# A mixture-of-experts layer behind cumulative attention: the dispatch reordered, and the last gathers tied to the tiles in use

## The chip, the cores and the metric

The kernel runs on one core of a Trainium2 chip. The metric is the device time of one execution in microseconds, as the median of several runs.

## The reference

Two residual blocks on x of 2 x 512 tokens by 256 features, all in f32. The first is attention without a score matrix (cumulative sums over the tokens), the second a mixture of 16 experts, of which each token takes two, with one shared expert that every token takes.

```
x = x + layernorm(attention(layernorm(x)))
x = x + layernorm(ffn(layernorm(x)))

# ffn
logits = xt @ Wr.T + bias                 # 1024 x 16
topk_val, topk_idx = top_k(softmax(logits), 2);  w = topk_val / (sum(topk_val) + 1e-9)
y[t,e] = (silu(xt @ Wg[e]) * (xt @ Wu[e])) @ Wd[e]
routed = sum over the two chosen e of w * y[t,e]
shared = silu(xt @ sWg) * (xt @ sWu) @ sWd
return routed + shared
```

For the reference's own inputs the 2048 choices fall on the 16 experts as 86, 222, 159, 47, 77, 193, 76, 18, 50, 101, 197, 102, 110, 82, 392 and 136. Each expert's share rounded up to whole tiles of 128 rows makes 24 tiles. For other inputs it can be anything from 16 to 31.

## The kernel before, in words

It is written engine by engine: each engine's block is a list of instructions in the order of the code, with semaphores between the engines. Nothing else sets an order, so an instruction that waits holds up all behind it on its engine. The DMA queue of SyncE (SP) and that of GpSimd (POOL) are two such lists.

Until about 50 us attention runs, and the experts' gate and up weights are split into a high and a low part (`w_hi`, `w_lo`). Then:

- **Router.** TensorE (PE) turns the attention rows (`att_transposed`, L421) and x (`x_transposed`, L432) and multiplies both by the router's weights (`token_logits`, L440). ScalarE (ACT) copies the turned x out of PSUM (`x_features`, L641), adds up the squares of the rows (L619) and normalises them into `rows` (`normalise`, L633), which SP writes to `normed` in HBM (L307). VectorE (DVE) adds the two logits (L975), picks two experts per token and counts where each choice goes (L984 to L1021).
- **Slots.** Every choice gets a row in one of 32 tiles of 128 rows; a tile belongs to one expert. To find which token stands in which slot, DVE, POOL and ACT make one-hot tables (`tile_hot` L1012, `pos_hot` L1018, `tile_hi` L1149, `tile_lo` L760), PE multiplies them (L569), and DVE turns the sums into `token_of` (L1024, L1025). Slots without a choice hold token 0.
- **Shared expert.** PE turns the normalised rows (`rows_turned`, L520), multiplies them (`shared_half`, L529), ACT and DVE gate them (L652, L918), PE applies the down weights (`shared_rows`, L538), and ACT copies the result to `y_shared` (`shared_out`, L657). `b` is the half of the tokens (512 each).
- **Routed loop.** The 32 tiles are taken in 16 pairs, p = 0 to 15. POOL gathers each tile's rows from `normed` with an indirect DMA (L1159, two for a pair, a ring of four pairs). PE turns them (`turn`, L467), DVE and ACT split them into `xh` and `xl`, PE multiplies (`gate_up`, L481), turns (`turn_act`, L491) and applies the down weights (`down`, L502); the even pairs' results are copied out by DVE (`y_even`, L940) and the odd pairs' by ACT (`y_odd`, L724) to `y_tiles`, and SP writes them to `y_slots` in HBM (`store`, L312). All 16 pairs run, whether or not any token is in them.
- **Combination.** For eight groups of 128 tokens POOL gathers from `y_slots` the row of the first and of the second choice (L1168, 16 indirect DMAs, `y_choice`). DVE adds the first to the shared part (L1063) and the second to that (L1071), takes the statistics (L1058), and the last layernorm and residual follow in three groups of tokens (3, 3 and 2).

The wait ahead of the last gathers asks for every store of each of the ring's four slots:

```
            for u in range(RING):
                g.wait_ge(y_out[u], 16 * (PAIRS - FIRST) // RING)
```

`keep_warm` (L384) are matmuls whose results nobody reads.

## Time and profile before

| | |
|---|---|
| median of 3 runs | 170.52 us (169.11 to 170.73) |
| the profiled execution | 170.46 us, of which 168.7 us is the span from first to last instruction |
| busy share of the span | PE 75%, DVE 59%, ACT 47%, POOL 50% |
| mean granted TensorE clock | 0.88 |
| chain that ended last, by engine | PE 58%, POOL 12%, DVE 12%, DMA 7%, issue 6%, ACT 3% |

All rows are of this one execution. The 1.8 us between its time and its span lie outside the trace. A start in a row is counted from the first instruction; `x8` is a number of records; what stands in brackets is how long the engine was idle before, and what ended it. An f32 matmul leaves two records, a transpose one.

### The profile page before, as it was taken

The numbers are of one execution on the slowest core, as the hardware profiler recorded it, in microseconds if no ns is written. First come the engines' busy times: TensorE is split into PE (matmuls) and PEld (weight loads), VectorE is DVE, ScalarE is ACT, GpSimd is POOL, SyncE is SP. The second block draws the span as 40 slices with busy tenths as digits, with TensorE's granted clock in tenths as the row PEclk, the third lists the DMA queues.
The fourth block names the chain that finished last, engine by engine and source line by source line (L and its number), as shares of the span: only waits on it lengthen the run. The fifth ranks groups of instructions, "written<-read, shape, count | busy, mean of one in ns | idle before, by whom it ended". The sixth has DMA issues, their size and how long they took to land.

```text
span 168.7 us, 2431 instructions
## 1 busy us (share of the span) xinstructions
PE 127.2 (75%) x671; PEld 90.6 (54%) x672; DVE 98.9 (59%) x258; ACT 79.3 (47%) x166; POOL 84.9 (50%) x96
## 2 busy tenths in 40 slices
PE   4899999999969999978898999999999800000000
PEld 1376444434459976535568999998998600000000
DVE  1866585999998829653433535535444321568763
ACT  3064947774833736662534455465455450022141
POOL 7203694999790000032777777777200007777750
PEclk9999999999999655999999999999999985555555
DMA  4992535079800002310343466679986252336313
GB/s 143 300 390 107 186 96 157 14 211 309 299 9 0 6 0 79 106 64 0 93 98 111 109 181 205 173 171 108 130 134 231 93 170 73 114 93 181 99 54 133
DMA packets 15242, 22.05 MB, mean 131 GB/s; under 512 B 1664, under 2 KB 11008, under 8 KB 15232
## 3 DMA queue, kind: packets, MB, share of 16 engines
q1 hardware_dynamic: 12928, 15.63, 28.1%
q0 software_dynamic: 2304, 6.29, 18.4%
q8 instruction: 5, 0.08, 0.2%
q14 instruction: 5, 0.04, 0.1%
HBM read 15.63 MB, written 6.29 MB: 130 GB/s over the span
## 4 chain that ended last, share of the span: by engine, by line
PE 58%; POOL 12%; DVE 12%; DMA 7%; issue 6%; ACT 3%; SPq 0%; DVEq 0%; POOLq 0%
PE bank L481 12%; PE bank L344 10%; PE bank L502 8%; PE bank L440 6%; POOL h_feat L1168 5%; POOL m_feat L1168 4%; PE bank L467 4%; POOL s_feat L1159 3%; DVE p_feat L890 3%; PE bank L384 3%; PE bank L353 2%; PE bank L529 2%; PE bank L363 2%; PE bank L491 2%; DMA s_feat<-normed,token_of 2%
## 5 line engine op out<-in xcount | busy, mean ns | idle before, releaser
L1159 POOL DMA_INDIRECT s_feat<-normed,token_of x32 | 30.7, 961 | 15.2 <-issue 8.8
L923 DVE TENSOR_TENSOR xl<-bank,xh 128x512 fp32r<-128x512 f32 x16 | 11.1, 691 | 22.5 <-ACT xh L699 22.5
L344 PE MATMUL bank<-h_feat,w_attn 128*128 128x512 f32 x48 | 21.3, 592 | 0.0
L1168 POOL DMA_INDIRECT h_feat<-y_slots,slot_of x8 | 8.0, 1005 | 21.9 <-DMA y_slots<-p_feat 19.8
L481 PE MATMUL bank<-w_hi,xh 128*128 x62 | 17.5, 305 | 0.0
L502 PE MATMUL bank<-w_down,act_rows 128*128 x62 | 16.4, 388 | 0.6 <-ACT act_rows L714 0.5
L481 PE MATMUL bank<-w_lo,xh 128*128 x62 | 16.2, 282 | 0.0
L344 PEld LDWEIGHTS bank<-h_feat,w_attn 128*128 128x128 f32 x48 | 9.0, 190 | 11.0 <-issue 10.5
L1118 POOL TENSOR_TENSOR w_lo<-w_stage,w_hi 128x512 fp32r<-128x512 f32 x8 | 10.0, 1269 | 8.6 <-DVE rows L833 8.1
L384 PE MATMUL bank<-ones_bf 128*128 128x512 bf16 x36 | 12.0, 492 | 2.8 <-POOL earlier L1096 2.1
L481 PE MATMUL bank<-w_hi,xl 128*128 x62 | 12.4, 281 | 0.0
L610 ACT ACTIVATE ln_t<-ln_t 128x4 f32<-128x4 f32 (+3 forms) x6 | 1.2, 204 | 23.7 <-DVE ln_t L817 23.7
L1149 POOL TENSOR_TENSOR w_stage<-e_feat,idx_f 128x512 bf16<-128x512 f32 x1 | 1.6, 1574 | 21.4 <-DVE e_feat L1012 21.4
L502 PEld LDWEIGHTS bank<-w_down,act_rows 128*128 128x128 f32 x62 | 10.6, 189 | 2.3 <-issue 1.2
L481 PEld LDWEIGHTS bank<-w_lo,xh 128*128 128x128 f32 x62 | 11.8, 190 | 0.0
L481 PEld LDWEIGHTS bank<-w_hi,xh 128*128 128x128 f32 x62 | 11.7, 188 | 0.1
L699 ACT ACTIVATE xh<-bank 128x512 fp32r<-128x512 f32 x16 | 9.6, 598 | 4.2 <-PE bank L467 3.6
L714 ACT ACTIVATE act_rows<-bank 128x256 f32<-128x256 f32 x16 | 6.1, 383 | 10.8 <-PE bank L491 10.8
L706 ACT ACTIVATE w_attn<-bank 128x256 f32<-128x256 f32 x16 | 6.1, 383 | 10.2 <-PE bank L481 10.2
L1118 POOL TENSOR_TENSOR w_lo<-rows,w_hi 128x512 fp32r<-128x512 f32 x8 | 10.0, 1272 | 0.9 <-ACT w_hi L665 0.9
L467 PE MATMUL bank<-ident,s_feat 128*128 128x128 f32 x64 | 9.8, 275 | 0.8 <-DMA s_feat<-normed,token_of 0.8
L930 DVE TENSOR_TENSOR w_attn<-w_attn,bank 128x256 f32<-128x256 f32 x16 | 6.7, 421 | 6.0 <-ACT w_attn L706 5.9
(161 smaller groups left out, 287.6 us busy)
## 6 DMA issues: line engine op xcount, KB each, us to landing
y_slots<-p_feat SPq DMA_DIRECT2D x16, 256.0 KB, 2.7
w_down<-expert_w SPq DMA_DIRECT2D x1, 2176.0 KB, 11.4
w_stage<-expert_w SPq DMA_DIRECT2D x8, 256.0 KB, 3.6
rows<-expert_w SPq DMA_DIRECT2D x8, 256.0 KB, 3.1
x_tok<-x SPq DMA_DIRECT2D x4, 256.0 KB, 3.8
w_attn<-attn_w SPq DMA_DIRECT2D x2, 512.0 KB, 6.6
normed<-rows SPq DMA_DIRECT2D x2, 512.0 KB, 3.0
out<-e_feat SPq DMA_DIRECT2D x2, 384.0 KB, 2.5
```

The source lines that it names most:

```text
L344: last = pe.matmul(att_bank(pair, oc)[:], w[:, ic, oc * P:(oc + 1) * P], src[:, ic, b * S:(b + 1) * S], start=ic == 0, stop=ic == C - 1)
L384: pe.matmul(unused[:], ones_bf[:], warm_rows, start=True, stop=True)
L440: last = pe.matmul(dst[:, j * E:(j + 1) * E], src[:, c, j * P:(j + 1) * P], wr_centred[:, c, :], start=c == 0, stop=c == C - 1)
L467: last = pe.transpose(bank[2 + par][:, (t * C + c) * P:(t * C + c + 1) * P], x_tiles[:, u, t, c * P:(c + 1) * P], ident[:])
L481: last = pe.matmul(dst, a[:, u, t, c, :], w[:, bass.ds(experts[t], 1), c * GU:(c + 1) * GU], start=n == 0, stop=n == len(parts) - 1)
L502: last = pe.matmul(dst, act_rows[:, par, t, :], w_down[:, bass.ds(experts[t], 1), :], start=True, stop=True)
L699: act.activation(xh[:, u].rearrange("p t c s -> p (t c s)"), bank[2 + par][:], ACT.Copy).then_inc(hi_done, 1)
L923: v.tensor_tensor(xl[:, u].rearrange("p t c s -> p (t c s)"), bank[2 + par][:], xh[:, u].rearrange("p t c s -> p (t c s)").bitcast(F32), A ...
L930: v.tensor_tensor(act_t[:, par], silu_t[:, par], bank[4 + par][:].rearrange("p (t g) -> p t g", t=2)[:, :, P:GU], ALU.mult).then_inc(act_d ...
L1118: g.tensor_tensor(w_lo[:, e], stages[plan[n][0]], w_hi[:, e].bitcast(F32), ALU.subtract).then_inc(w_lo_pool, 1)
L1159: g.indirect_dma_start(out=x_tiles[:, p % RING, t], out_offset=None, in_=normed, in_offset=bass.IndirectOffsetOnAxis(token_of[:, m:m + 1], ...
L1168: g.indirect_dma_start(out=y_choice[k][:, j], out_offset=None, in_=y_slots, in_offset=bass.IndirectOffsetOnAxis(slot_of[:, k, j:j + 1], 0) ...
```

## The change

**Order on the router's stretch.** The logits of the attention rows of b = 0 are multiplied before those of b = 1 are turned; x is turned in four units of (b, feature half) instead of two of b, the fourth into the bank that the first has left.

**Order in the dispatch.** ACT's `tile_lo` stands ahead of `xn_features(1)` and of the shared expert's silu, whose table load is behind it too; PE's token matmuls stand ahead of the shared expert's second half; DVE's `shared_gated(0)` stands behind `token_of`. The two exponentials of the gate weights (ACT) and the five instructions that make the weights (DVE) move from behind the loop to the dispatch.

**Half of the shared down matmuls** (b = 1) move behind PE's loop. Their result stays in PSUM banks 4 and 5, from where DVE's first addition reads it; the copies by ACT fall away, and PE waits for two of them instead of four. Its gated input moves to a part of `e_feat`.

**The wait ahead of the last gathers.** DVE counts for each of the ring's slots how many pairs have a tile in use (`used`, three small instructions). POOL loads the four counts into registers, waits for so many stores of each slot, writes a word behind each wait, and waits for the four words. With 24 tiles in use that is three stores of each slot: pairs 0 to 11.

**Around it.** SP writes 2 MB of zeros over the last 16 tiles of `y_slots`, ahead of the two writes to `normed` on the same queue; the stores of pairs 8 to 15 are written out behind a wait for that, those of 0 to 7 stay in a loop. The copy of pair 14 goes from DVE to ACT.

```
-        XT_BANKS, XNT_BANKS = [(2, 3), (6, 7)], [(0, 1), (4, 5)]
-        GATE_BANK, UP_BANK, Y_BANKS = [2, 7], [6, 0], [1, 4, 5, 6]
+        XT_UNITS = [(b, c) for b in range(B) for c in range(C)]
+        XT_BANKS, XNT_BANKS = [2, 6, 7, 2], [(0, 1), (4, 5)]
+        GATE_BANK, UP_BANK, Y_BANKS = [2, 7], [6, 0], [1, 4, 4, 5]
...
             sp.dma_start(w_down[:], expert_w[:, :, C * GU:]).then_inc(down_in, 16)
+            sp.wait_ge(zeros_ready, 1)
+            unused = y_slots.rearrange("(m p) d -> p m d", p=P)[:, 2 * ALWAYS_USED:]
+            sp.dma_start(unused, zeros[:].rearrange("p (o d) -> p o d", o=1).to_broadcast([P, TILES - 2 * ALWAYS_USED, D])).then_inc(y_zeroed, 16)
             for b in range(B):
                 sp.wait_ge(xn_ready, (b + 1) * JB)
...
             att_transposed(0, 0)
+            token_logits(att_logits, e_feat, 0)
+            att_transposed(1, 2)
             x_transposed(0)
-            att_transposed(1, 2)
             x_transposed(1)
+            x_transposed(2)
+            pe.wait_ge(xT_ready, 1)
+            x_transposed(3)
+            token_logits(att_logits, e_feat, 1)
             pe.wait_ge(xT_ready, C)
-            token_logits(att_logits, e_feat, 0)
-            token_logits(att_logits, e_feat, 1)
             token_logits(x_logits, x_feat, 0)
...
             rows_turned(1)
-            shared_half(1, GATE_BANK[1], 0, shared_gate)
 
             pe.wait_ge(tile_lo_ready, 1)
             pe.wait_ge(tile_hi_ready, 1)
...
             last.then_inc(token_psum, 1)
+            shared_half(1, GATE_BANK[1], 0, shared_gate)
             shared_half(1, UP_BANK[1], 1, shared_up)
             pe.wait_ge(down_in, 16)
             shared_rows(0)
-            shared_rows(1)
-
-            pe.wait_ge(shared_y, NJ // 2)
+
+            pe.wait_ge(shared_ready, B)
+            pe.wait_ge(shared_y, JB // 2)
             pe.wait_ge(w_lo_pool, E - N_DVE)
...
             routed_steps(pe, STEPS_BEFORE, step, STEPS_AFTER)
+            shared_rows(1)
...
             normalise(0)
+            act.wait_ge(logits_ready, 2)
+            act.activation(exp_e, diff_e, ACT.Exp).then_inc(exp_ready, 1)
+            act.activation(rs[:, 4], rs[:, 6], ACT.Exp).then_inc(exp_ready, 1)
             xn_features(0)
             normalise(1)
-            xn_features(1)
-            shared_silu_of(0)
             act.wait_ge(w_lo_pool, E - N_DVE)
             act.wait_ge(tile_hot_ready, 1)
             act.activation(tile_lo, tile_hot, ACT.Copy, scale=tok_lo).then_inc(tile_lo_ready, 1)
+            xn_features(1)
+            shared_silu_of(0)
             shared_silu_of(1)
...
+            chain(v.tensor_scalar(used[:], tile_no[0:1].rearrange("p (i u t) -> p u i t", u=RING, t=2)[:, :, :, 0], before[0:1, E:E + 1], None,
+                                  ALU.is_lt))
+            chain(v.tensor_reduce(used_sum[:], used[:], AX_X, ALU.add))
+            v.tensor_scalar(used_i[:], used_sum[:], 16.0, None, ALU.mult).then_inc(used_ready, 1)
...
             g.wait_ge(slot_ready, 1)
+            g.wait_ge(used_ready, 1)
+            stored = [g.value_load(used_i[0:1, u:u + 1], min_val=16 * MIN_STORED, max_val=16 * PER_SLOT) for u in range(RING)]
             for u in range(RING):
-                g.wait_ge(y_out[u], 16 * (PAIRS - FIRST) // RING)
+                g.wait_ge(y_out[u], stored[u])
+                g.tensor_tensor(all_stored[:, u:u + 1], used[:, u, 0:1], used[:, u, 0:1], ALU.add).then_inc(used_stored, 1)
+            g.wait_ge(used_stored, RING)
```

PE between the last projection and the logits, before: `e_feat` holds the attention rows, `h_feat` the turned x.

```order
L421 MATMUL bank<-ident,e_feat 128x128 x8
L432 MATMUL bank<-ident,x_tok 128x128 x8
L421 MATMUL bank<-ident,e_feat 128x128 x8
L432 MATMUL bank<-ident,x_tok 128x128 x8
L440 MATMUL bank<-wr_centred,e_feat 128x16 x16
L440 MATMUL bank<-wr_centred,h_feat 128x16 x16
```

The same place on PE now.

```order
L437 MATMUL bank<-ident,e_feat 128x128 x8
L455 MATMUL bank<-wr_centred,e_feat 128x16 x8
L437 MATMUL bank<-ident,e_feat 128x128 x8
L447 MATMUL bank<-ident,x_tok 128x128 x16
L455 MATMUL bank<-wr_centred,e_feat 128x16 x8
L455 MATMUL bank<-wr_centred,h_feat 128x16 x16
```

Half of the attention logits have moved up between the two groups of attention transposes, and all 16 transposes of x stand behind the second group.

ACT from the first half of the normalised rows to the shared expert's second silu, before: `w_stage` is written by `tile_lo`, `m_feat` by `xn_features`, `w_attn` by the silu.

```order
L633 ACTIVATE rows<-x_tok,ln_t 128x256 x4
L647 ACTIVATE m_feat<-bank 128x512 x2
L633 ACTIVATE rows<-x_tok,ln_t 128x256 x4
L647 ACTIVATE m_feat<-bank 128x512 x2
L652 ACT_TABLE_LOAD
L652 ACTIVATE w_attn<-bank 128x512
L760 ACTIVATE w_stage<-e_feat,idx_f 128x16x32
L652 ACTIVATE w_attn<-bank 128x512
```

The same stretch of ACT now; L777 and L778 are the exponentials.

```order
L654 ACTIVATE rows<-x_tok,ln_t 128x256 x4
L777 ACTIVATE w_attn<-w_attn 128x128
L778 ACTIVATE w_attn<-w_attn 128x8
L668 ACTIVATE m_feat<-bank 128x512 x2
L654 ACTIVATE rows<-x_tok,ln_t 128x256 x4
L783 ACTIVATE w_stage<-e_feat,idx_f 128x16x32
L668 ACTIVATE m_feat<-bank 128x512 x2
L673 ACT_TABLE_LOAD
L673 ACTIVATE w_attn<-bank 128x512
L673 ACTIVATE e_feat<-bank 128x512
```

`tile_lo` has moved ahead of three instructions and a table load, and two exponentials stand in front of the first `xn_features`.

POOL from the last of the rows' gathers to the first of the results' gathers, now; before, the first row below was followed directly by the last two.

```order
L1194 DMA s_feat<-normed,token_of 128x256 x32
L1200 TENSOR_LOAD used_i
L1200 ISA x2
L1200 TENSOR_LOAD used_i
L1200 ISA x2
L1200 TENSOR_LOAD used_i
L1200 ISA x2
L1200 TENSOR_LOAD used_i
L1200 ISA x2
L1203 TENSOR_TENSOR all_stored<-used 1x1 x4
L1207 DMA h_feat<-y_slots,slot_of 128x256
L1207 DMA m_feat<-y_slots,slot_of 128x256
```

Four register loads and four one-word additions, each behind the wait for its slot's stores, have come between.

## Rows read from the trace of the kernel before

**Rows 1.** Chain that ended last, from the last store on (start, us, what).

```profile
135.93 2.34 DMA y_slots<-p_feat
138.34 0.75 issue
139.09 0.94 POOL h_feat L1168
...
158.55 2.87 DMA m_feat<-y_slots,slot_of
```

**Rows 2.** The same chain, through the dispatch to the routed loop.

```profile
76.61 1.20 PE bank L569 x16
...
79.14 1.17 POOL s_feat L1159
...
85.86 3.27 DMA s_feat<-normed,token_of
```

**Rows 3.** Timeline around pair 11's copy, engine by engine.

```profile
128.48 0.59 ACT L724 ACTIVATE p_feat<-bank 128x512 f32<-128x512 f32 x1
129.24 0.37 SPq L312 DMA_DIRECT2D y_slots<-p_feat  x1
```

**Rows 4.** DMA issues at 129 to 131 us (count, KB, us to landing).

```profile
y_slots<-p_feat SPq DMA_DIRECT2D x1, 256.0 KB, 2.1
```

**Rows 5.** Timeline of the dispatch, all engines (the last row: behind the loop).

```profile
71.02 0.69 DVE L1012 TENSOR_TENSOR e_feat<-w_attn,idx_f 128x512 f32<-128x512 f32 x1
71.83 2.15 DVE L1018 TENSOR_TENSOR w_stage<-pos_nos,pos_of 128x1024 bf16<-128x1024 bf16 x2
71.85 1.57 POOL L1149 TENSOR_TENSOR w_stage<-e_feat,idx_f 128x512 bf16<-128x512 f32 x1 [21.38 <-DVE e_feat L1012]
72.95 1.08 ACT L647 ACTIVATE m_feat<-bank 128x512 f32<-128x512 f32 x2 [2.93 <-PE bank L520]
75.84 0.71 ACT L760 ACTIVATE w_stage<-e_feat,idx_f 128x512 bf16<-128x512 f32 x1
77.62 1.96 PE L529 MATMUL bank<-m_feat,w_shared 128*128 128x512 f32 x4
79.42 3.62 PE L538 MATMUL bank<-w_down,w_attn 128*128 128x256 f32 x16
83.73 1.04 PE L384 MATMUL bank<-ones_bf 128*128 128x512 bf16 x4 [0.69 <-ACT q_feat L657]
...
89.17 0.66 PE L467 MATMUL bank<-ident,s_feat 128*128 128x128 f32 x4 [0.76 <-DMA s_feat<-normed,token_of]
...
136.84 0.31 ACT L780 ACTIVATE w_attn<-w_attn 128x128 f32<-128x128 f32 x1
```

**Rows 6.** Timeline of the router's stretch, all engines.

```profile
47.95 1.04 PE L432 MATMUL bank<-ident,x_tok 128*128 128x128 f32 x8
50.26 1.09 PE L421 MATMUL bank<-ident,e_feat 128*128 128x128 f32 x8 [1.27 <-DVE e_feat L897]
52.06 3.64 PE L440 MATMUL bank<-wr_centred,e_feat 128*128 128x16 f32 x32
55.56 6.23 PE L440 MATMUL bank<-wr_centred,h_feat 128*128 128x16 f32 x32
60.50 0.21 ACT L627 ACTIVATE ln_t<-ln_t 128x8 f32<-128x8 f32 x1
61.82 0.29 DVE L975 TENSOR_TENSOR p_feat<-bank,ln_t 128x128 f32<-128x128 f32 x1 [3.46 <-PE bank L440]
```

**Rows 7.** Busy time by stretch (us; PE, PEld, DVE, ACT, POOL, then clock, DMA).

```profile
52.00:55.50 3.50, 3.50 (x35) 3.50 (x32) 2.78 (x18) 1.50 (x4) 0.00 (x0) 1.00 0.00 0
56.50:61.80 5.30, 5.30 (x26) 5.23 (x27) 1.86 (x5) 4.15 (x18) 0.00 (x0) 0.50 0.00 2
```

**Rows 8.** DMA issues of the page (KB each, median us to landing).

```profile
w_down<-expert_w SPq DMA_DIRECT2D x1, 2176.0 KB, 11.4
normed<-rows SPq DMA_DIRECT2D x2, 512.0 KB, 3.0
```

More of the change, by code:

```diff
@@ L107, in block_kernel @@
         x_feat, xn_feat = h_feat, m_feat
-        shared_act = [w_attn[:, n].rearrange("p c d -> p (c d)") for n in range(B)]
+        shared_act = [w_attn[:, 0].rearrange("p c d -> p (c d)"), e_feat[:, 1, 0:S]]
         total = s_feat[:].rearrange("p c (j d) -> p (c j) d", d=D)
@@ L140, in block_kernel @@
         token_f = w_attn[:, 2, 0, 4 * TILES + 2 * E:5 * TILES + 2 * E]
+        PER_SLOT = PAIRS // RING
+        MIN_STORED = ((K * T) // P + 1) // 2 // RING
+        used = sb("used", [1, RING, PER_SLOT])
+        used_sum = sb("used_sum", [1, RING])
+        used_i = sb("used_i", [1, RING], I32)
+        all_stored = sb("all_stored", [1, RING])
+        zeros = sb("zeros", [P, D])
+        ALWAYS_USED = RING * MIN_STORED
         tile_e_i = sb("tile_e_i", [1, TILES], I32)
@@ L313, in store @@
                              .rearrange("o p t d -> (o p) t d"), y_tiles[:, p % RING]).then_inc(y_out[p % RING], 16)
-            with sp.Fori(0, (PAIRS - FIRST) // RING, 1) as i:
+            with sp.Fori(0, ALWAYS_USED // RING, 1) as i:
                 for u in range(RING):
                     store(FIRST + u, i * RING)
+            sp.wait_ge(y_zeroed, 16)
+            for p in range(ALWAYS_USED, PAIRS):
+                store(p)
             for o, a in enumerate(OUT_GROUPS):
@@ L424, in att_transposed, with x_transposed @@
                         last.then_inc(aT_psum, 1)
-            def x_transposed(b):
-                pe.wait_ge(a_ready, (b + 1) * C)
+            def x_transposed(n):
+                b, c = XT_UNITS[n]
                 for j in range(JB):
                     pe.wait_ge(x_in[2 * b + j // (JB // 2)], 16)
-                    for c in range(C):
-                        last = pe.transpose(bank[XT_BANKS[b][c]][:, j * P:(j + 1) * P],
-                                            x_tok[:, b * JB + j, c * P:(c + 1) * P], ident[:])
+                    last = pe.transpose(bank[XT_BANKS[n]][:, j * P:(j + 1) * P],
+                                        x_tok[:, b * JB + j, c * P:(c + 1) * P], ident[:])
                 last.then_inc(xT_psum, 1)
@@ L634, in normalise, with x_features @@
                                    scale=ln_t[:, N_FFN, 5, j:j + 1]).then_inc(xn_ready, 1)
-            def x_features(b):
+            def x_features(n):
+                b, c = XT_UNITS[n]
                 act.wait_ge(v_psum, B * C)
-                act.wait_ge(xT_psum, b + 1)
-                for c in range(C):
-                    act.activation(x_feat[:, c, b * S:(b + 1) * S], bank[XT_BANKS[b][c]][:], ACT.Copy).then_inc(xT_ready, 1)
+                act.wait_ge(xT_psum, n + 1)
+                act.activation(x_feat[:, c, b * S:(b + 1) * S], bank[XT_BANKS[n]][:], ACT.Copy).then_inc(xT_ready, 1)
             def xn_features(b):
@@ L716, in y_odd @@
             def y_odd(p, i=0):
-                if p % 2 == 0:
+                if p % 2 == 0 and p != PAIRS - 2:
                     return
@@ L745, in _ @@
             split_hi(12, E)
-            x_features(0)
-            x_features(1)
+            for n in range(3):
+                x_features(n)
             roots(ATT_NORM)
+            x_features(3)
             act.wait_ge(w_lo_pool, 1 + max(n for n in range(E) if plan[n][0] >= N_OWN))
@@ L760, in _ @@
             act.activation(tile_lo, tile_hot, ACT.Copy, scale=tok_lo).then_inc(tile_lo_ready, 1)
+            xn_features(1)
+            shared_silu_of(0)
             shared_silu_of(1)
-            for n in range(NJ // 2):
+            for n in range(JB // 2):
                 shared_out(n)
@@ L959, in _ @@
             refine(ATT_NORM)
-            v.wait_ge(xT_psum, B)
+            v.wait_ge(xT_psum, B * C)
             add_attention(0)
@@ L1043, in _, with shared_part @@
             routed_steps(v, STEPS_BEFORE, step, STEPS_AFTER)
[L1046 to L1054 removed]
+            v.wait_ge(gates_ready, 1)
+            v.wait_ge(shared_y, JB // 2)
+            def shared_part(j):
+                if j < JB:
+                    return y_shared[:, j]
+                v.wait_ge(shared_down, j // 2 + 1)
+                return bank[Y_BANKS[j // 2]][:, (j % 2) * D:(j % 2 + 1) * D]
             def sum_statistics(j):
@@ L1111, in _ @@
             g.memset(squares_sum[:], 0.0).then_inc(consts3, 1)
+            g.memset(zeros[:], 0.0).then_inc(zeros_ready, 1)
             pool_experts = taken_by(POOL)
```

47 lines of the change are left out of this document (24 added, 23 removed).

## The prediction

> **What bounds the kernel now.** I read the page's chain by engine first, then the chain in order of time from its end backwards, then the timelines of the two places that the change touches. PE leads the chain, but its end is a row of 16 gathers that POOL issues one behind the other: the first starts at 139.09, the last at 158.55, so 19.5 us, and from the last one's start to the end of the span (168.7) it is 10.15 us more [rows 1]. What releases the first is the store of pair 15, issued at 135.93 and landed 2.34 later. So whatever lets the first gather start earlier moves everything behind it.
>
> Further back the loop is PE's, and its start is set by data: POOL issues the rows' gathers from 79.14 on, and the one that starts at 85.86 lands 3.27 later, at 89.13, where PE, idle for 0.76 us, takes it up [rows 2, 5]. The gathers wait for `token_of`, that for the 16 records of L569 at 76.61, and those for `tile_lo` on ACT, which began only at 75.84, behind other work of ACT [rows 2, 5]. Before that the chain goes through PE's logits: DVE stands idle for 3.46 us until they end at 61.8 [rows 6].
>
> All times below are on the clock of the trace of before; a term is what its place moves by, and the terms add up, since each place waits for the one ahead of it.
>
> **Part one, the wait ahead of the last gathers.** With 24 tiles in use the counts are three stores of each slot, and the last of these is pair 11's. ACT copies the odd pairs; the copy at 128.48 is pair 11's (two more follow), SP issues its store at 129.24 [rows 3], and it lands 2.1 us later, at 131.34 [rows 4]. From landing to the first gather it took 0.75 plus some 0.1 before [rows 1], and I keep that. New between them is one addition of one word and a second wait; the register loads and the three other additions are done while POOL waits. No row has such a pair of steps. It can't cost less than nothing, and the nearest row for the upper end is POOL's way from a semaphore to its gather, 0.75 [rows 1]. I take 0.3, nearer to the low end, since an addition needs no descriptors. The first gather then starts at 131.34 + 0.8 + 0.3 = 132.4 instead of 139.09: **6.7 us**, between 6.2 and 7.0.
>
> What is late next? DVE needs gate weights (moved ahead), shared parts and gathers. The b = 1 half of the shared down is half of the 16 records of 3.62 us, so 1.8 us behind PE's last matmul [rows 5]; it is needed with the ninth gather, eight of the fifteen steps that make the 19.5 us, so 10 us, behind the first, so it costs nothing; without that cover it would cost its 1.8 us. Reading it from PSUM and not from SBUF touches four additions that wait for a gather anyway. Pair 14's copy on ACT, and the stores of pairs 12 to 15, are waited for by nobody any more; they share the DMA engines with the first gathers, which delays their landing, not POOL's pace. The tail goes on at POOL's pace.
>
> **Part two, the dispatch.** In the new order ACT can run `tile_lo` right behind `tile_hot`, whose last word is out at 71.02 + 0.69 = 71.71 [rows 5]. Is ACT free then? It was idle for 2.93 us up to 72.95, so from 70.02. The exponentials now stand ahead of `xn_features(0)` and so of `normalise(1)`; the first of them takes 0.31 [rows 5], the second, on a sixteenth of the elements, no more, and they wait for DVE's differences. I put that at 0.9 us of delay, up to 1.7 would be free. So `tile_lo` ends at about 72.5, POOL's `tile_hi` at 71.85 + 1.57 = 73.42, DVE's two halves of `pos_hot` at 72.9 and 73.98 [rows 5]. The token matmuls need 1.20 us for 16 [rows 2]: the first eight from 73.45, the last eight from 74.05, to 74.65 instead of 77.81. DVE's reduction no longer meets the shared expert's gating in front of it. **3.1 us** for `token_of` and for every gather behind it.
>
> Two things could take that back. The second write to `normed` is delayed with `normalise(1)`: ACT's end at 70.9, about 0.4 to issue, and 3.0 to land [rows 8] make 74.3; `token_of` comes at 75.1, so 0.8 us is left. And PE must be at the loop's start in time: 74.65 + 2 x 1.96 for the second shared half, 1.8 for the first half of the shared down, 0.7 for ACT's copy, which PE also waited for before (0.69), makes 81.1 for the warming matmuls that began at 83.73 [rows 5]. That is 2.6 us earlier, 0.5 less than the data. Before, PE stood idle for 0.76 us ahead of 89.17, so it still arrives in time, but barely. The low end of this term is 2.6.
>
> The gate weights' five instructions and three for the counts on DVE lie behind `token_of`, and ahead of what PE needs at 80.4; they are as small as the 128x8 ones of any layernorm, and they end before. The loop itself has the same instructions on PE.
>
> **Part three, the router's stretch.** PE's order changes around an idle time of 1.27 us ahead of 50.26, when DVE's second half of the attention rows comes [rows 6]. Before, 8 transposes of x (1.04 us) stood in it, now 16 of the 64 logit records do, which take 16 x 3.64 / 32 = 1.82 us: 48.1 to 49.9. From 50.26 on, PE now has 8 + 16 transposes, to 53.2, then 16 records to 55.05, then the 32 with x, which began at 55.56. So 0.5 us at the high clock. But these last 32 did not run at one clock: 6.23 us for 32 is 0.195 each, against 0.114 for the 32 before, and the granted clock was 1.00 (2.4 GHz) at 52 to 55.5 and 0.50 (1.2 GHz) at 56.5 to 61.8 [rows 6, 7]. If it falls at the same moment, 0.5 us at the high clock is worth 0.5 x 0.195 / 0.114 = **0.9 us** at the low one.
>
> **The sum.** 6.7 + 3.1 + 0.9 = 10.7 us off the profiled execution's 170.46 gives 159.8. Its time is 0.06 below the median, so nothing is added.
>
> At nothing I cost the 2 MB of zeros: issued behind `w_down`, whose 2176 KB landed after 11.4 us [rows 8], at a time when the queue has nothing else; at 52 to 62 us the DMA engines moved nothing [rows 7]. At `w_down`'s pace they take 10.7 us of that hole.
>
> **The rivals.**
>
> The clock stays at 2.4 GHz through the logits. The logits end at 55.05 + 3.65 = 58.7. DVE then waits for ACT's root of the squares, there at 60.71 [rows 6], where before it went on from the two additions at about 62.6. Part three is 1.9 and the time **158.8**. For it: fewer idle moments on PE ahead of the logits. Against it: the same 64 thin records fill the stretch.
>
> The clock falls before the attention logits of b = 1. In the trace PE kept 2.4 GHz through the transposes and the first 32 logit records, and lost it after these [rows 6, 7]; now 24 transposes stand in one piece ahead of 48 such records. At 0.195 each from 53.2 on these end at 62.6, 0.8 us later than before. Part three is -0.8 and the time **161.5**. The Trainium skill (TensorE: Matmul & The Clock Gate, section Part 4: PE-mode transpose) says that a transpose doesn't count as PE being busy in the way a matmul does. By that rule this rival is the likelier one; the trace neither bears it out nor denies it, since the clock stayed up through 16 transposes after 50.26.
>
> The count doesn't shorten the wait, because it comes out as four for each slot. Part one is gone: 170.46 - 4.0 = **166.5**. Against it: `used` compares the first tile of each pair with the sum of all experts' tiles, 24.
>
> It ends slower than before: the zeros block `normed`. They stand ahead of it on SP's queue, and each partition's one row is read 16 times over. At `w_down`'s pace they are through by 60. `normed` is late from the point where they last beyond some 70 us; above 12 us more than that, the gain is eaten. At four times `w_down`'s price per byte, 43 us from about 48, the rows land near 94 and not 74.3, 19 us behind `token_of`: 159.8 + 19 = **179**. Nothing in the trace asks such a price of a write: 512 KB of `normed` land in 3.0 [rows 8].
>
> **How the numbers follow.** Forecast 0.66, clock up 0.12, clock down early 0.12, no shorter wait 0.03, slower by the zeros 0.03, and 0.04 for a cost that I don't see, on either side of 166. The ends of the forecast's own terms (6.2 to 7.0, 2.6 to 3.2, and for part three 0.4 to 1.4, by when the clock falls) give 158.9 to 161.3. The range takes in both cases of the clock with some of these ends: 158.2 to 162.6. A measurement of this kernel tells about 1% from no change. Faster by more needs 168.8 or less: all cases but the last ones, 0.94; within 1% 0.02; slower 0.04.
>
> **What would show it.** The first of the last gathers starts about 10.7 us earlier, near 128.4 on its own clock, and right behind pair 11's store, not pair 15's; the 16 gathers still take 19 to 20 us. The token matmuls end near 73.7, with `pos_hot` as what they wait for and not `tile_lo`, and the first of the rows' gathers starts near 75.1. The logits end near 60.9, and the granted clock falls near 56. I am wrong if POOL's loads and waits put more than a microsecond between store and gather, if DVE can't keep POOL's pace in the tail, or if PE comes to the loop later than the data.

## The result, and the profile after

The changed kernel takes 157.77 us (median; 157.58 to 158.58), the kernel before beside it 169.81 us: ratio 0.929, 95% interval 0.923 to 0.935. The prediction said 159.8, and 158.2 for its lower end; it was 2.0 us too high, and 0.4 us outside its range. On two other chips the changed kernel's medians were 158.20 and 158.64. The profiled execution of after took 158.58, of which 156.8 is the span: it is the slowest of its set, 0.8 above the median, and itself within the predicted range. Ratios here leave disturbed runs out (among them one of 229.19 us of the run g1 below), medians don't.

The page of after: the chain by engine, the clock in 40 slices, three DMA issues.

```profile
PEclk9999999999999975999999999999999999755555
...
PE 31%; POOL 25%; DVE 18%; DMA 12%; issue 10%; ACT 2%; DVEq 0%; ACTq 0%; POOLq 0%
...
w_down<-expert_w SPq DMA_DIRECT2D x1, 2176.0 KB, 12.2
...
y_slots<-zeros SPq DMA_DIRECT2D x1, 2048.0 KB, 16.8
...
normed<-rows SPq DMA_DIRECT2D x2, 512.0 KB, 2.9
```

PE's share of the chain has fallen from 58 to 31%, POOL's has risen from 12 to 25: the chain now goes through the rows' gathers too. The zeros hold nothing up in this trace. They are issued at 37.59, right behind `w_down` and not after it has landed, and land 16.8 later, at 54.4; the first write to `normed` is issued at 63.95. `w_down` lands 0.8 later than in [rows 8] and isn't used before 75.67, and the rows of `normed` land as they did.

The chain of after, from the token matmuls to the last row of POOL's gathers.

```profile
71.27 1.06 PE bank L588 x16
72.35 0.23 DVE w_attn L1045
72.61 0.19 DVE token_of L1046
72.84 0.81 issue
73.65 1.18 POOL s_feat L1194
...
110.41 9.25 DMA s_feat<-normed,token_of
...
119.70 0.66 PE bank L485 x4
...
124.28 0.60 ACT p_feat L745
124.89 2.13 DMA y_slots<-p_feat
127.02 0.07 issue
127.09 0.20 POOL all_stored L1203
127.28 0.26 issue
127.54 0.96 POOL h_feat L1207
...
141.44 4.15 DMA m_feat<-y_slots,slot_of
```

The first of the last gathers starts at 127.54 instead of 139.09 [rows 1], behind the store of pair 11 (ACT's copy at 124.28) and not of pair 15. From the store's landing it is 0.07 to the word, 0.20 for the word, and 0.26 to the gather.

Timeline of after, from x's transposes to PE's first wait in the loop.

```profile
50.32 1.09 PE L437 MATMUL bank<-ident,e_feat 128*128 128x128 f32 x8 [0.45 <-DVE e_feat L919]
51.25 2.00 PE L447 MATMUL bank<-ident,x_tok 128*128 128x128 f32 x16
53.09 1.86 PE L455 MATMUL bank<-wr_centred,e_feat 128*128 128x16 f32 x16
54.79 5.36 PE L455 MATMUL bank<-wr_centred,h_feat 128*128 128x16 f32 x32
60.19 0.29 DVE L997 TENSOR_TENSOR p_feat<-bank,ln_t 128x128 f32<-128x128 f32 x1 [1.77 <-PE bank L455]
63.61 1.04 PE L538 MATMUL bank<-ident,rows 128*128 128x128 f32 x8
65.57 0.22 PE L569 MATMUL bank<-chosen,earlier 128*128 128x128 bf16 x1
69.39 0.72 ACT L783 ACTIVATE w_stage<-e_feat,idx_f 128x512 bf16<-128x512 f32 x1 [0.37 <-DVE e_feat L1034]
69.42 2.15 DVE L1040 TENSOR_TENSOR w_stage<-pos_nos,pos_of 128x1024 bf16<-128x1024 bf16 x2
83.99 0.66 PE L485 MATMUL bank<-ident,s_feat 128*128 128x128 f32 x4 [1.03 <-DMA s_feat<-normed,token_of]
```

`tile_lo` (L783) now follows `tile_hot` at once, and the token matmuls end with `pos_hot` (L1040). DVE waits 1.77 for the logits instead of 3.46 [rows 6].

Busy time by stretch of before (first fence; a stretch not shown yet) and of after. The number ahead of the last two is the granted clock.

```profile
61.80:65.40 3.60, 3.60 (x9) 1.29 (x8) 3.27 (x26) 1.92 (x4) 0.00 (x0) 0.50 0.00 0
```

```profile
56.50:61.80 5.30, 5.30 (x24) 4.20 (x24) 3.33 (x13) 3.89 (x16) 0.00 (x0) 0.51 0.00 0
61.80:65.40 3.60, 3.60 (x19) 1.89 (x17) 3.39 (x31) 2.08 (x4) 0.00 (x0) 0.77 0.15 50
```

In both the clock is at 1.2 GHz from some 56.5 on; in after it is back at 2.4 GHz within the second stretch, in before it is not. So in before the transposes of the normalised rows, ahead of the ranks, still ran slowly; after has 1.04 for the same row (at 63.61 above).

```profile
65.42 1.64 PE L520 MATMUL bank<-ident,rows 128*128 128x128 f32 x8
```

Stage by stage (a stage is the start of one row less the start of the one before; "ranks" are the first records of L549 before, L569 after):

| stage | before | after | gain | predicted |
|---|---|---|---|---|
| start to ranks | 67.97 | 65.57 | 2.40 | 0.9 |
| ranks to first gather of rows | 11.17 | 8.08 | 3.09 | 3.1 |
| to the copy of pair 11 | 49.34 | 50.63 | -1.29 | 0 |
| to first gather of results | 10.61 | 3.26 | 7.35 | 6.7 |

Together 11.55; the last 16 gathers take 0.32 less, and the span is 11.9 shorter.

### The profile page after: what moved, and what is told of

Its sections match the earlier page's. It is cut to its first block, busy times and chain, and to the rows that moved or that the text cites. A ratio compares the mean times of both kernels' runs of the same rounds, so it can differ in the third digit from the quotient of the medians.

```text
span 156.8 us, 2432 instructions
## 1 busy us (share of the span) xinstructions
PE 125.3 (80%) x671; PEld 89.2 (57%) x672; DVE 98.4 (63%) x260; ACT 78.7 (50%) x165; POOL 85.4 (54%) x101
## 4 chain that ended last, share of the span: by engine, by line
PE 31%; POOL 25%; DVE 18%; DMA 12%; issue 10%; ACT 2%; DVEq 0%; ACTq 0%; POOLq 0%
POOL s_feat L1194 18%; PE bank L360 11%; DMA s_feat<-normed,token_of 6%; PE bank L455 4%; POOL h_feat L1207 4%; DVE p_feat L912 3%; POOL m_feat L1207 3%; DMA m_feat<-y_slots,slot_of 3%; PE bank L547 2%; PE bank L369 2%; PE bank L379 2%; DMA x_tok<-x 2%; DVE s_feat L911 2%; DVE e_feat L919 2%; DVE s_feat L881 1%
## 5 line engine op out<-in xcount | busy, mean ns | idle before, releaser
L400 PE MATMUL bank<-ones_bf 128*128 128x512 bf16 x36 | 11.9, 489 | 2.9 <-POOL earlier L1130 2.1
L499 PE MATMUL bank<-w_hi,xl 128*128 x62 | 12.4, 281 | 0.0
L735 ACT ACTIVATE act_rows<-bank 128x256 f32<-128x256 f32 x16 | 6.1, 383 | 10.8 <-PE bank L509 10.8
L881 DVE TENSOR_TENSOR_SCAN s_feat<-e_feat,bank 128x512 f32<-128x512 f32 x8 | 9.4, 1210 | 1.3 <-ACT e_feat L701 1.3
## 6 DMA issues: line engine op xcount, KB each, us to landing
y_slots<-zeros SPq DMA_DIRECT2D x1, 2048.0 KB, 16.8
```

The costliest lines, as they stand in the source:

```text
L400: pe.matmul(unused[:], ones_bf[:], warm_rows, start=True, stop=True)
L499: last = pe.matmul(dst, a[:, u, t, c, :], w[:, bass.ds(experts[t], 1), c * GU:(c + 1) * GU], start=n == 0, stop=n == len(parts) - 1)
L881: v.tensor_tensor_scan(s_feat[:, c, a], e_feat[:, c, a], score_bank(which, b, c)[:], 0.0, ALU.add, ALU.bypass).then_inc(sum_ready, 1)
```

## The experiments

The ratios are to the kernel before on the same chip. The changed kernel itself, run twice more (a0 and a2, below), gives the scale: 0.925 (0.920 to 0.929) and 0.934 (0.927 to 0.941). So a difference below 0.01 between two sets tells nothing by itself, and the traces have to.

> The changed kernel unaltered, beside the three others of this set on one chip. Theory: 157.5 to 158.6 as before. Rival, that its time swings with how soon the first rows land ahead of PE (PE waited 1.03 us there in one run of it, 1.74 us in the run with own rows): single runs spread over more than 1.5 us.

The single runs spread as the rival had it: a0's go from 157.38 to 160.34, a2's from 157.71 to 160.09. But in the three profiles of this kernel (a0, a2, after) PE's waits for the first rows, 0.85, 1.40 and 1.03 us, differ less than the start of the ranks: 64.97, 67.23 and 65.57.

**Each part undone alone.** The theory: three separate terms. The rival: the terms cover each other, so that undoing one costs less.

```
u1  -  g.wait_ge(y_out[u], stored[u])
    +  g.wait_ge(y_out[u], 16 * PER_SLOT)
u2  PE's order, banks and copies of the router's stretch as before
u3  ACT: xn_features(1), shared_silu_of(0) ahead of tile_lo; PE: shared_half(1, gate)
    ahead of the token matmuls; DVE: shared_gated(0) ahead of token_of
```

> The changed kernel, but POOL waits for all four stores of each slot again (constants in place of the counts; the loads and one-word additions stay). Theory: the count is worth what lies between pair 11's store and pair 15's, so the first of the last gathers starts 6 to 7.4 us later and the time is 163.8 to 165.2. Rival: gathers that start early land late beside the stores of pairs 12 to 15 and give part back in the tail, so undoing costs only 4 to 5.5 us, 161.8 to 163.3, and the 16 gathers then take less than the 19.1 us of the changed kernel.

> The changed kernel with the order of before on PE and ACT between the projections and the logits (x turned ahead of the second attention half, all logits in a row). Theory, from the two traces: the router's stretch gave 2.4 us, 1.6 because the logits end earlier and 0.8 because the clock is back at 2.4 GHz before the transposes of the normalised rows, so the time goes to 160.2 (159.5 to 160.5) and the rank matmuls start near 68.0. Rival, the size that I predicted: 0.9 us, 158.7 (158.4 to 159.0), the rest of the gain being from elsewhere.

> The changed kernel with the dispatch's order of before: ACT's xn_features(1) and the first silu with its table load ahead of tile_lo, PE's first matmuls of the second shared half ahead of the token matmuls, DVE's first gating ahead of token_of. The gate weights and exponentials stay where the change put them. Theory: token_of comes 3.1 us later and with it everything, 160.3 to 161.2. Rival: PE's start of the loop is what binds (it stands behind the shared expert's work in either order), so undoing costs less than 1.5 us, under 159.3.

u1: 165.96 us, 0.974 (0.967 to 0.980). The first gather of results is at 134.02, behind the last store, 6.5 later than in after. u2: 159.93, 0.938 (0.934 to 0.943); ranks at 68.14. u3: 161.70, 0.948 (0.944 to 0.952); from ranks to first gather 11.95 instead of 8.08. Against the ratios of the changed kernel, 0.925 to 0.934, and at 170.5 us, the wait is worth 6.7 to 8.3 us, the dispatch 2.4 to 3.9, the router's order 0.7 to 2.3. Together 9.8 to 14.5, the whole being 12.0: no cover shows, but 2 us of it would not be told from the sets' noise. In the traces the three places move back by 6.5, 2.6 and 3.9, 12.9 together, which speaks against the rival. The times of u1 and u3 lie 0.8 and 0.5 above what their theories allowed.

**The count alone, on the kernel before.** The wait, the zeros and the unrolled stores are added; the gate weights stay behind the loop.

```
+  g.wait_ge(used_ready, 1)
+  stored = [g.value_load(used_i[0:1, u:u + 1], ...) for u in range(RING)]
...
-  g.wait_ge(y_out[u], 16 * (PAIRS - FIRST) // RING)
+  g.wait_ge(y_out[u], stored[u])
+  g.tensor_tensor(all_stored[:, u:u + 1], ...).then_inc(used_stored, 1)
+  g.wait_ge(used_stored, RING)
```

> The kernel before with the count alone: zeros, stores written out, used, loads, words, and the wait for the counted stores. The copy of pair 14 stays on DVE, the gate weights stay behind the loop. Theory: 6.5 to 7.4 us off, 163 to 164.3 where the kernel before takes 170.5, since DVE, which can start the combination only at 138.4, catches up with POOL's 1.25 us pace before the last gather. Rival: the late gate weights hold DVE up, so that the tail takes 2 to 4 us longer behind the first gather, 165.5 to 168.

163.18 us, 0.959 (0.949 to 0.969). From pair 11's copy to the first gather it is 3.27, as in after, and part one is worth 6.9 from ranks to that gather (64.18 instead of 71.12). The late gate weights cost nothing: from the first gather to the end it is 29.48, before 29.61.

**Why the first gather starts sooner.** In before it was 0.75 from the wait's end to the gather, in after 0.26 behind a word. Theory of w1: the word itself shortens the start.

```
w1  before: one such addition ahead of the first gather of rows, one ahead of that of results
w2  before: an addition behind each slot's wait, then g.wait_ge(word_done, RING)
f2  after: one addition ahead of the first gather of rows
```

> The kernel before, with one thing of the change added in two places: POOL adds one word behind its waits and ahead of its gathers, at the rows' first gather and at the results' first gather. Theory: a gather that POOL issues behind a wait starts 0.8 us after what it waited for, and behind a just finished addition 0.5 us after it, so both starts come 0.3 us sooner each in the trace (0.52 and not 0.81 from landing to the first gather) and the time falls by 0.5 us, a ratio of 0.995 to 0.999. Rival: the 0.5 us of the changed kernel is due to the registers' waits or to the loads having run before; then the words only add their 0.2 us each, 1.0 us from landing to gather, ratio 1.000 to 1.004.

> The kernel before with four one-word additions, one behind each slot's wait (all four stores, constants). Theory: in the changed kernel the first of the last gathers starts 0.52 us behind the store's landing because the earlier words have POOL's queue awake and its next instructions at hand; with four words the kernel before does the same, 0.45 to 0.6 us where it needs 0.81 (0.85 with one word), and gains 0.3 us. Rival: the short start needs the registers' waits; 0.85 us again.

> The changed kernel with one word added by POOL behind token_of and ahead of the rows' first gather. Theory: that gather starts 0.5 us behind token_of and not 0.8, and the loop, which waits for its first rows, moves along: 0.3 us less than the changed kernel in this set. Rival: PE's start binds as well, 0.0 to 0.1 us.

The chain of w1, then of w2, at the last store.

```profile
134.77 2.34 DMA y_slots<-p_feat
137.13 0.04 POOLq L1169
...
137.27 0.20 POOL word L1170
137.47 0.50 issue
137.96 0.97 POOL h_feat L1174
```

```profile
134.49 2.35 DMA y_slots<-p_feat
136.84 0.07 issue
136.91 0.19 POOL word L1168
137.10 0.26 issue
137.36 0.96 POOL h_feat L1172
```

w1 takes 0.85 from landing to gather, no less than before's 0.82: the theory falls. w2, with three words run earlier behind the other slots' waits, takes 0.52: words run behind earlier waits make both steps short, and registers aren't needed for it. Why they do isn't shown. f2's word ahead of the rows' gathers gains nothing (L588 to gather 2.50, in after 2.54), though POOL had ended `tile_hi` 1.94 ahead of it: the gather comes 0.57 behind the word. In after the word before the last had ended 2.36 ahead, and it is 0.26. In time 0.3 us doesn't show: w1 169.77, 0.993 (0.989 to 0.998); w2 170.59, 1.001 (0.995 to 1.007); f2 158.18, 0.925 (0.921 to 0.929), the changed kernel's own.

**The late landings.** In after a gather issued at 110.41 landed 9.25 later, and PE waited. Tiles without tokens gather token 0's row 128 times. Theory: this one row backs the queue up. f1 lets an empty slot gather the row with its partition's number, at one more DVE instruction; g1 lets the tiles from 24 on do so, which fits these inputs alone; f3 is f1 with f2's word.

```
f1  -  v.tensor_copy(token_of[:], token_f)
    +  own_row = (token_f == 0) * tok_lo;  token_of = token_f - 1 + own_row   # iota from 1
g1  -  IndirectOffsetOnAxis(token_of[:, m:m + 1], 0)
    +  IndirectOffsetOnAxis(token_of[:, m:m + 1] if m < 24 else own_row[:], 0)
```

> The changed kernel, but slots without a choice gather the row of their own partition number and not all the row of token 0 (one more DVE instruction of about 0.2 us ahead of token_of). Theory: the rows' gathers take up to 9 us to land from 105 us on because thousands of reads go to the same row of HBM; with that gone they land in 3 to 4 us, PE's wait of 0.57 us at pair 14 goes and pair 11's store comes up to 1.3 us earlier, 156.6 to 157.4. Rival: they land late because the stores and the gathers share the 16 DMA engines; then landing stays at 8 to 9 us and the time is 157.9 to 158.2.

> The changed kernel, but only the eight tiles that hold no token at all (24 to 31, fixed for these inputs) gather the row of their own partition number; empty slots of tiles in use still gather the row of token 0. Theory: the 9 us landings come from these eight tiles' reads of one row, they fall to 3 to 4 us, PE's late waits go, and since the loop's start is untouched the time falls by 0.3 to 1.0 us. Rival: PE has enough pairs ahead, the time is that of the changed kernel within 0.3 us.

> As f2, and slots without a choice gather the row of their partition number. Theory: with 9 us landings gone PE no longer waits at pair 14, which is worth up to 1 us when the loop's start is alike, against 0.2 us for the added instruction: 0.3 to 0.8 us less than f2. Rival: PE has enough pairs ahead that late landings cost nothing in the median, and spread rows land no sooner at the loop's start: 0.2 us more than f2, or more still as the earlier run of own rows had it (160.2 in the median).

The tile view of `normed`, last line but for the list, in after and in g1:

```profile
DMA to landing us min/median/max: 2.7/3.5/9.5
```

```profile
DMA to landing us min/median/max: 2.7/3.2/4.0
```

In f1 the longest is 4.8, in f3 4.2. So the cause of the late landings holds. That they cost the loop anything isn't shown: g1's loop to pair 11's copy takes 49.32, as before's, but a0, the changed kernel with landings of up to 8.1, takes 49.63, and there PE waits for none of the late ones. The times don't follow either: f1 160.17, 0.938 (0.932 to 0.944); f3 160.97, 0.936 (0.930 to 0.942); g1 159.79, 0.930 (0.920 to 0.940). In f1 PE waits 1.74 for the gather of pair 3 at 87.59 instead, in f3 1.56. The own rows aren't the reason, since k1 (below), without them, waits 1.58 at the same place; what is stays open.

**Half of the shared down ahead of the loop again.**

```
-  shared_rows(0)                      +  shared_rows(0); shared_rows(1)
-  pe.wait_ge(shared_y, JB // 2)       +  pe.wait_ge(shared_y, NJ // 2)
```

> The changed kernel with the second half of the shared down ahead of the loop again: 8 more records of PE, two more copies by ACT, and the first addition reading SBUF for all eight groups. If the move gives cover that the loop's start needs: PE is through with the halves only at about 78.2 + 1.9 = 80.1, ACT's last copy is out about 0.7 later, and the warming matmuls begin at 80.8 instead of 78.29; from them to pair 2's rows it is 4.7 without a wait, so PE takes these up at about 85.5 instead of 83.99, and the first of the last gathers is 1.2 to 1.6 later: ratio 0.007 to 0.009 above that of the changed kernel on the same chip. If the move is worth nothing, because a later wait of the loop for a gather (0.57 us at pair 14 in the changed kernel) gives the same end: both the wait at pair 2 and the one at pair 14 are gone, pair 11's copy stands within 0.4 of the changed kernel's, counted from the first gather of rows, and the ratios agree within 0.004.

u4: 160.09 us, 0.938 (0.930 to 0.946); the changed kernel on the same chip 158.64, 0.934. The two traces: PE's only wait at the loop's start in u4, and the two waits of the changed kernel (a2), for the rows of pairs 2 and 3; for pair 14 it doesn't wait in either.

```profile
83.18 1.04 PE L400 MATMUL bank<-ones_bf 128*128 128x512 bf16 x4 [0.69 <-ACT q_feat L675]
```

```profile
85.50 0.65 PE L485 MATMUL bank<-ident,s_feat 128*128 128x128 f32 x4 [0.83 <-DMA s_feat<-normed,token_of]
88.37 0.66 PE L485 MATMUL bank<-ident,s_feat 128*128 128x128 f32 x4 [0.57 <-DMA s_feat<-normed,token_of]
```

PE begins the warming matmuls 6.32 behind the first gather of rows instead of 4.63, so 1.7 later, and then doesn't wait. The copy of pair 11 comes 50.54 behind that gather, in a2 50.43: the 1.7 us are given back by the 1.40 of waits that vanish. The move is worth 0.1 in the loop of these two traces; the intervals of the times overlap.

**The clock in the router's stretch.** h1 puts matmuls that nobody reads among x's logits; r1 turns x's first unit ahead of the first attention logits, so that 20 transposes stand in one piece; k1 and k2 break up the 24.

```
h1  +  keep_warm(4, bank[6]);  token_logits(x, 0);  + keep_warm(3, bank[6]);  token_logits(x, 1)
r1  att_transposed(0, 0); x_transposed(0); token_logits(att, 0); att_transposed(1, 2); x_transposed(1) ...
k1  att_transposed(1, 2);  + keep_warm(3, bank[7]);  x_transposed(0) ...
k2  att_transposed(1, 2);  + keep_warm(2);  x_transposed(0); x_transposed(1);  + keep_warm(2) ...
```

> The changed kernel with seven wide matmuls that nobody reads among the logits of x (four ahead, three between the halves; at 2.4 GHz 0.215 us each, 1.5 us in all). Theory: the router's stretch swings by when the clock falls among the logits and when it comes back; held at 2.4 GHz, the logits of x end near 60.0 in spite of the added work, the rank matmuls start at 64.9 to 65.3 (65.6 to 65.9 in the runs where the clock fell, 65.0 where it did not), and the time is 0.3 to 0.7 us under the changed kernel's 157.8 to 158.2. Rival: the clock falls in any case because the logits are thin, and the 1.5 us (or 3 us at 1.2 GHz) come on top: 159.3 or more.

> The changed kernel once more, for the times of the kernel beside it: 157.5 to 158.5 us. If the part of the router's stretch that is over 0.8 us is a matter of when the clock falls in one execution, the ranks of this profile start at 10.1 to 11.1 us behind the first logits of x, as in the eight profiles of this order so far; if the order itself keeps the clock up, at about 10.1 as in the last one.

> The changed kernel with the first unit of x (4 transposes) turned ahead of the first attention logits instead of behind the second group of attention rows, so that 20 and not 24 transposes stand in one piece. In 6 of the 11 profiles of the changed order so far the granted clock fell to 0.50 within these 24 (at 50.7 to 51.4) and the logits of x began at 56.4 instead of 54.8. If the length of the piece is what lets it fall, it falls more seldom, x's logits begin at 54.4 (the unit fills 0.37 of the 0.45 us in which PE is idle), and the median is 0.5 to 1 us below that of the changed kernel (158.2 and 158.6 on other chips): about 157.5. If not, the logits begin at 54.4 or at 55.9, as it comes, and the median is lower by at most 0.4.

> The changed kernel with three matmuls that nobody reads between the 8 attention transposes and the 16 of x: 0.65 us of PE's time. If transposes in one piece let the clock fall, it stays at 1.00 there, the logits of x begin at 55.45 in the profile, and the highest time is no more than 1 us above the lowest (in the changed kernel: 157.4 to 160.3), with a median of 158.2 to 158.8. If the clock falls by itself at a moment that has nothing to do with this stretch, the logits begin at 55.45 or at 57.0, and the median is 0.65 above the changed kernel's, at 159.

> As the kernel beside it, with two such matmuls ahead of x's first unit and two behind its second, 0.86 us in all, so that no more than 8 transposes stand in one piece. If the piece's length counts, the clock stays at 1.00 from 50 to 56 and x's logits begin at 55.65; times within 1 us of each other, median 158.4 to 159. If not, logits at 55.65 or 57.2, median 0.9 above the changed kernel's.

PE's timeline of a2, the changed kernel once more, and the clock of two of its stretches.

```profile
50.36 1.23 PE L437 MATMUL bank<-ident,e_feat 128*128 128x128 f32 x8 [0.45 <-DVE e_feat L919]
51.38 3.49 PE L447 MATMUL bank<-ident,x_tok 128*128 128x128 f32 x16
54.70 1.86 PE L455 MATMUL bank<-wr_centred,e_feat 128*128 128x16 f32 x16
```

```profile
51.00:54.00 3.00, 3.00 (x18) 3.00 (x16) 2.77 (x15) 1.19 (x2) 0.00 (x0) 0.53 0.30 105
54.00:58.00 4.00, 4.00 (x36) 4.00 (x34) 2.65 (x10) 2.76 (x9) 0.00 (x0) 0.93 0.02 6
```

The same program as after, but the clock falls at 51.2, at the end of the attention transposes, comes back at 54.6 for the attention logits, and falls again among x's, at 58.0. x's logits start at 56.41 instead of 54.79, ranks at 67.23 instead of 65.57; that is 10.82 behind x's logits, so the order doesn't keep the clock up. In 7 of the 13 profiles with the new order (r1 not counted) it fell there, in 6 not; in the 5 profiles with before's order (before, w1, w2, s1, u2) never. In a0's (157.38 us) it stayed at 1.00 up to 58 and 0.93 to 59: x's logits took 3.73.

h1: 159.55, 0.934 (0.927 to 0.941). Its transposes were slow as well; behind them the clock stayed up to 60.8, but x's logits with the seven matmuls among them ended only at 61.90, and then it was at 1.2 GHz to 67.6, over the transposes of the normalised rows. Ranks start at 68.50: the theory falls. k1: 159.13, 0.937 (0.932 to 0.942), clock up to 59 as in a0, x's logits at 55.43, ranks at 65.17; but its runs lie 1.4 apart, and the median is that of the case in which the added matmuls don't help. k2: 159.96, 0.939 (0.932 to 0.946); x's logits at 57.23, and here the clock had fallen before the first of the added matmuls:

```profile
50.31 1.43 PE L437 MATMUL bank<-ident,e_feat 128*128 128x128 f32 x8 [0.45 <-DVE e_feat L921]
51.53 1.06 PE L400 MATMUL bank<-ones_bf 128*128 128x512 bf16 x2
52.39 1.91 PE L447 MATMUL bank<-ident,x_tok 128*128 128x128 f32 x8
```

So a long piece of transposes isn't needed for it: eight of them were enough, behind 16 logit records and 0.45 us idle. r1: 157.44, 0.928 (0.923 to 0.934); clock up through the 20 transposes, x's logits at 54.30, but then low from 55.6 to 65.8, ranks at 66.73. Its median is the lowest seen, but its interval is that of the changed kernel, so it isn't shown to be better. No run is shown to beat the changed kernel. The changed kernel without its zeros wasn't tried.

One thing in the traces sorts these profiles. PE begins with 13 warming matmuls, at 2.12 or 2.13 in every run. They start 0.43 us apart until the clock has come up, then 0.22 (such matmuls do the same at 60 to 63, at 1.2 GHz, and at 64.5, at 2.4 GHz, in after), so what the 13 take tells when it came up. The same program three times: after, a2, a0.

```profile
2.12 4.58 PE L400 MATMUL bank<-ones_bf 128*128 128x512 bf16 x13 [2.12 <-POOL earlier L1130]
```

```profile
2.12 5.28 PE L400 MATMUL bank<-ones_bf 128*128 128x512 bf16 x13 [2.12 <-POOL earlier L1130]
```

```profile
2.13 5.69 PE L400 MATMUL bank<-ones_bf 128*128 128x512 bf16 x13 [2.13 <-POOL earlier L1130]
```

In the 13 profiles these matmuls take 4.94 to 5.31 us in the seven in which the clock fell among the transposes, and 4.35 to 4.58 or 5.69 to 5.72 in the six in which it didn't. So k1 (5.72) and r1 (5.73), which kept the clock through the transposes, are of a kind with a0, and k2 (5.15) is of a kind with a2: what the added matmuls or the shorter piece do can't be read from them. No run sets the moment at which the clock comes up, so that it decides isn't shown.

## Why the prediction was right or wrong

**Part two was right.** 3.1 us predicted, 3.09 measured, 3.87 in u3's trace, where it is undone. `tile_lo` follows `tile_hot` (69.39 behind 68.61 + 0.69), and the token matmuls wait for `pos_hot`, as said.

**Part one: right mechanism, mis-sized by 0.65.** The term took 0.8 from landing to gather and 0.3 for the word on top, 3.9 from the copy on. Measured are 3.26 in after, 3.27 in s1: the word doesn't come on top of the start, it replaces most of it. w2 shows that the words run ahead are what does it. Even the low bound of 0 for the word was too high, since I kept the 0.75 under it. I had ruled out a cost below nothing with a reason about the word alone; the pair of steps together did cost less than before.

**Part three: the term that failed most, 2.4 instead of 0.9.** I priced 0.5 us of PE's order by the clock of the profile of before, took it that the clock falls at the same moment, and put nothing for what stands behind the logits. In after the clock did fall at the same moment (56.6, in before 56.4). But the logits ended 1.64 earlier (60.15 for 61.79) and not 0.9. The 0.5 itself was too small: it sets the end of one row, 55.05, against the start of another, 55.56; by the ends in [rows 6] (52.06 + 3.64 = 55.70) it is 0.65, and x's logits began 0.77 earlier (54.79). The other 0.76 is the clock's return, which counts as well as its fall. In before it was still at 1.2 GHz for most of 66 to 67 (granted 0.68, after 0.50 from 57 on), and the transposes of the normalised rows, ahead of the ranks, took 1.64; in after it was back within 63 to 64 (0.79, then 1.00), and they took 1.04.

Nor is 2.4 what the order is worth in every execution. From the start of x's logits to ranks it is 12.41 in before and 12.26 in u2, but 10.78, 10.77 and 10.78 in w1, w2 and s1, all with the order of before. Ranks start at 66.3 to 66.4 in these three, and with the new order at 65.0 to 65.9 where the clock held through the transposes and at 66.9 to 68.8 where it fell among them. Set beside each other by what the 13 matmuls at PE's start took, from one to four profiles a side (k1, k2 and h1 left out, which have matmuls added):

| the 13 matmuls | ranks, order of before | ranks, new order | gain |
|---|---|---|---|
| 4.35 to 4.58 us | 67.97 (before) | 65.57 to 65.87 (after, u1, f1, f3) | 2.1 to 2.4 |
| 4.92 to 5.01 us | 66.27 to 66.44 (w1, w2, s1) | 68.78 (u4) | -2.5 to -2.3 |
| 5.63 to 5.69 us | 68.14 (u2) | 64.97 (a0) | 3.2 |

For the new order's profiles at 5.17 to 5.31 us (u3, g1, a2, f2, ranks at 67.1 to 67.3) there is none of the old order. So no one number stands for this term. That after lies 0.8 ahead of w1, w2 and s1 is not the 0.9 come true. Over whole sets of runs the order is worth 0.7 to 2.3 us (u2).

**The rival of an early fall was underrated.** I gave it 0.12; it came in 7 of 13 profiles, though not in the one shown as after. The Trainium skill (TensorE: Matmul & The Clock Gate, section Part 4: PE-mode transpose) says that a transpose doesn't count as PE being busy in the way a matmul does; by that the fall was to be expected, and these seven profiles agree, the other six don't. But k2, where eight transposes were enough, and the order of before, where 32 of them in two pieces never let the clock fall, show that the count of transposes doesn't settle it. The fall goes with when the clock came up at PE's start; the cause stays open. Its price was too high: I let all logits that follow run at the low clock to 62.6, while in a2 the clock was back at 54.6 and the logits ended at 61.9.

**The rival of a clock that stays up**, also at 0.12, came in a0 and k1. In a0 the logits ended at 58.54, as priced (58.7), but ranks started 3.0 earlier than in before and not 1.9: I had again left out the clock's return, at 62.3 there and at 66.6 in before.

**The loop: -1.3, predicted 0.** "PE still arrives in time, but barely" was right: in after PE waits for the rows of pair 2 (1.03 at 83.99, in before 0.76 [rows 5]). What I missed is a second wait, for the gather of 9.25 (0.57 at 119.70). Before had landings of up to 8.8 too, but PE waited for none of them. The two make 0.8 of the 1.3; the rest stands in no wait for a gather. Late landings needn't cost this: a0 has them without the second wait. Over the kernels with the count this stage took 49.3 to 50.8, so part of it is the execution.

**The sum.** Of 10.7 predicted, part three gave 1.5 more, part one 0.65 more, the gathers of the tail 0.3 more, the loop 1.3 less: 170.46 - 11.9 = 158.6, the profiled execution. Its median is 0.8 lower, and the kernel before, too, came out lower beside it: 169.81 for the 170.46 from which I subtracted. The range had no term for an execution's own clock, on either side of the comparison, and was too narrow by that.

**The rest.** Zeros, `normed`, the moved gate weights, the reads from PSUM: nothing, as costed, though the zeros took 16.8 us and not 10.7, beside `w_down` and not behind it. The shared half behind the loop: PE's 1.7 us earlier start is real and given back in the loop (u4).

## What to carry to other kernels

Where one engine is followed by gathers that need only part of what it makes, wait for that part: this wait alone was worth 7 us of 170, and counting it on chip cost nothing that the traces show. A term that rests on when the clock falls or returns needs more than one profile of the kernel before, since the same order of instructions gave 10.8 and 12.4 us for the same stretch. Compare profiles in which the clock came up alike at the start. Ahead of a gain at a loop's start, ask what the loop waits for next: 1.7 us of PE's time came to 0.1.

## What the runs showed of the hardware

- A gather of POOL behind a wait starts 0.82 (before) or 0.85 (w1, behind one word) after the landing, and 0.52 behind a word when another had ended 0.6 (w2) or 2.4 (after) before it.
- Gathers in which 128 indices name the same row land up to 9.5 us after their issue; 4.0 at most where the eight empty tiles name distinct rows (g1). POOL's own pace, 0.95 + 0.30 each, doesn't change.
- The clock fell, came back and fell again in one run of 128x128 transposes and 128x16 products (a2: 0.53 at 51 to 54, 0.93 at 54 to 58; low from 51.2 to 54.6), while PE was busy throughout.
- In one and the same program the clock came up within the first 13 matmuls at different moments (these took 4.58, 5.28 and 5.69 us in after, a2 and a0), and its fall, some 50 us on, came at 56.6, 51.2 and 58.9.
